# Down-projection adapters in full float32 on tiles of the TensorE array, in a four-stage residual kernel

**Trace summary.** How to read it: one execution, slowest core, us unless ns; L and a number is a source line. 1 busy time by engine, 2 the same in 40 slices (tenths; PEclk the granted TensorE clock), 3 DMA queues, 4 the chain that set the end, 5 groups by cost and what they waited for, 6 DMA issues and landing times.

```text
span 306.5 us, 4791 instructions
## 1 busy us (share of the span) xinstructions
PE 290.6 (95%) x1415; PEld 238.5 (78%) x1415; DVE 171.7 (56%) x282; ACT 130.7 (43%) x218; POOL 90.6 (30%) x156
## 2 busy tenths in 40 slices
PE   8859999979979999999999999999999999999994
PEld 3538788858768888888888888888888888888893
DVE  3996985946657575433455335874375433452252
ACT  2777465864624343432443422733053432341132
POOL 0260090012492795412222012000465452220000
PEclk9999999999999999999999999999999999999999
DMA  6954231210135455343232334032565344300003
GB/s 171 406 226 148 65 113 66 86 35 34 28 115 177 134 190 161 127 137 122 94 127 73 132 137 126 14 106 68 161 199 173 117 137 134 128 12 0 2 34 137
DMA packets 22964, 35.63 MB, mean 116 GB/s; under 512 B 4068, under 2 KB 12388, under 8 KB 22948
## 3 DMA queue, kind: packets, MB, share of 16 engines
q1 hardware_dynamic: 21844, 35.09, 34.9%
q10 hardware_dynamic: 1104, 0.35, 0.5%
HBM read 32.29 MB, written 2.10 MB: 112 GB/s over the span
## 4 chain that ended last, share of the span: by engine, by line
PE 82%; DVE 10%; SPq 2%; ACT 2%; issue 1%; DMA 1%; DVEq 0%; ACTq 0%
PE ps L367 22%; PE ps L369 22%; PE ps L368 22%; PE ps L506 3%; DVE w1q L993 3%; DVE y_lo L893 2%; SPq L309 2%; PE ps L565 2%; PE ps L537 2%; PE ps L535 2%; PE ps L378 2%; PE ps L479 1%; PE ps L394 1%; DVE w_lo L893 1%; ACT w1q L688 1%
## 5 line engine op out<-in xcount | busy, mean ns | idle before, releaser
L367 PE MATMUL ps<-y_hi,wgu_hi 128*128 128x512 f32 x176 | 69.4, 395 | 0.0
L369 PE MATMUL ps<-y_hi,wgu_lo 128*128 128x512 f32 x176 | 69.4, 394 | 0.0
L368 PE MATMUL ps<-y_lo,wgu_hi 128*128 128x512 f32 x176 | 69.2, 393 | 0.0
L1263 POOL CAST ad<-adr 128x64 fp32r<-128x64 f32 (+1 forms) x22 | 9.1, 416 | 145.6 <-PE ps L369 123.3
L1099 DVE TENSOR_TENSOR act<-silu_g,ps 128x512 f32<-128x512 f32 x22 | 15.1, 686 | 60.8 <-PE ps L506 60.8
L673 ACT ACTIVATE act_hi<-act 128x512 fp32r<-128x512 f32 x22 | 13.9, 633 | 64.1 <-DVE act L1099 64.1
L369 PEld LDWEIGHTS ps<-y_hi,wgu_lo 128*128 128x128 f32 x176 | 33.0, 188 | 7.9
L368 PEld LDWEIGHTS ps<-y_lo,wgu_hi 128*128 128x128 f32 x176 | 33.1, 188 | 6.7
L367 PEld LDWEIGHTS ps<-y_hi,wgu_hi 128*128 128x128 f32 x176 | 33.0, 188 | 6.5
L367 PE MATMUL ps<-act_hi,wd_hi 128*128 128x512 f32 x88 | 34.4, 391 | 0.0
L368 PE MATMUL ps<-act_lo,wd_hi 128*128 128x512 f32 x88 | 34.4, 391 | 0.0
(11 more groups left out here) (158 smaller groups left out, 524.5 us busy)
## 6 DMA issues: line engine op xcount, KB each, us to landing
wgu<-wgu_dram SPq DMA_DIRECT2D x22, 512.0 KB, 3.4
blr<-bgu_dram SPq DMA_DIRECT2D x88, 64.0 KB
wd<-wd_dram SPq DMA_DIRECT2D x22, 256.0 KB, 3.8
w<-w_dram SPq DMA_DIRECT2D x4, 512.0 KB, 8.7
y<-x_dram SPq DMA_DIRECT2D x4, 512.0 KB, 9.2
out_dram<-y SPq DMA_DIRECT2D x7, 256.0 KB, 3.1
bdr<-bd_dram SPq DMA_DIRECT2D x8, 128.0 KB
a3r<-a_dram SPq DMA_DIRECT2D x8, 128.0 KB
```

Of the source, the lines that this page charges most:

```text
L367: nc.tensor.matmul(out, w_hi, r_hi, start=start, stop=False, skip_group_check=True)
L368: nc.tensor.matmul(out, w_hi, r_lo, start=False, stop=False, skip_group_check=True)
L369: return nc.tensor.matmul(out, w_lo, r_hi, start=False, stop=stop, skip_group_check=True)
L1263: copy(ad[:, s, :, 0], ad_raw(j, h))
```

**Old kernel.**

- time, median of 3 runs: 308.3 us (308.04 to 308.31)
- the profiled execution's own time: 308.48 us
- its span, first to last instruction: 306.5 us, granted TensorE clock 1.000
- TensorE matmul busy: 290.6 us (95%), 1415 instructions
- TensorE weight load busy: 238.5 us (78%)
- VectorE, ScalarE, GpSimd busy: 171.7, 130.7, 90.6 us (56%, 43%, 30%)
- DMA: 35.63 MB, mean 116 GB/s
- chain of work that ended last: 82% TensorE, 10% VectorE

**Reference program.**

```python
def lora_add(base, inp, A, B):
    Ab = A[layer_idx][lora_indices]
    Bb = B[layer_idx][lora_indices]
    t = jnp.einsum('bri,bni->bnr', Ab, inp)          # ranks: 16 per token
    return base + jnp.einsum('bor,bnr->bno', Bb, t) * SCALE   # SCALE = 0.5
gate = lora_add(jnp.einsum('bnh,fh->bnf', x, W_gate), x, A_gate, B_gate)
up = lora_add(jnp.einsum('bnh,fh->bnf', x, W_up), x, A_up, B_up)
act = jax.nn.silu(gate) * up                          # F = 1376 features, padded to 11 blocks of 128
down = lora_add(jnp.einsum('bnf,hf->bnh', act, W_down), act, A_down, B_down)
# x = x + down, then the fourth layer: another rank-16 pair per batch (A, B of L3)
```

**Modification.** The ranks of the down adapter are computed by plain float32 products, one per batch: 128 rows, 16 weight columns and 128 tokens each, each on its own 32-column tile of the array, so that the four batches' ranks land on partitions 0, 32, 64 and 96. They read `act` itself, not its two parts. GpSimd makes one copy of a block's weights where it made three, and VectorE's subtraction is gone. ScalarE copies the ranks out with the scale 0.5 in four small instructions. The second factor is loaded as it is (16 rows per batch, no stacked copies), and `down_lora` becomes 16 float32 products of 16 rows, 128 weight columns and 128 tokens on row tiles, in four turns; in each turn the four batches' products go to four different PSUM banks, and between turns TensorE waits for its own last product. VectorE's next write into `act` also waits for the down projection that last used the buffer.

```diff
-        ad = sb("ad", [P, 2, HB, G4, R], F32R, at=region + 28 * KB)
+        ad = sb("ad", [P, 2, HB, R], at=region + 28 * KB)
-        bdr = sb("bdr", [P, 2, D])
-        bd = sb("bd", [P, 4, D], F32R)
+        bd = sb("bd", [P, 2, D])
+        td2 = sb("td2", [P, 2, BT])
@@ SyncE
+            def load_bd(b):
+                row = (b % HB) * 2 * R
+                sp.dma_start(bd[row:row + R, b // HB],
+                             t["bd"][bass.ds(adapter2(b), 1)].rearrange("a r n -> (a r) n")).then_inc(ld_bd, 16)
...
-                    sp.dma_start(grouped(bdr[:, b // 2], b % 2),
-                                 repeated(t["bd"][bass.ds(i2, 1)].rearrange("a r n -> (a r) n"))).then_inc(ld_bd, 16)
@@ TensorE
-            def t_down(q, s, first):
+            def t_down(q, s, first, last_=False):
                 n = 2 * q + s
-                pe.wait_ge(a_ah, n + 1)
-                pe.wait_ge(v_al, n + 1)
+                pe.wait_ge(v_act, n + 1)
                 pe.wait_ge(p_ad, n + 1)
-                pe.wait_ge(v_ad, n + 1)
-                for p in range(2):
-                    cols = slice(p * 2 * BT, (p + 1) * 2 * BT)
-                    out = ps[:, TDOWN, cols]
-                    w = ad[:, s, 2 * p:2 * p + 2].rearrange("p b g r -> p (b g r)")
-                    nc.tensor.matmul(out, w, act_hi[:, s, cols], start=(first and p == 0), stop=False,
-                                     skip_group_check=True)
-                    last = nc.tensor.matmul(out, w, act_lo[:, s, cols], start=False, stop=False,
-                                            skip_group_check=True)
+                for b in range(HB):
+                    row = b * 2 * R
+                    last = nc.tensor.matmul(ps[row:row + R, TDOWN, b * BT:(b + 1) * BT], ad[:, s, b],
+                                            act[:, s, b * BT:(b + 1) * BT], start=first, stop=last_,
+                                            skip_group_check=True, tile_position=(0, row))
                 return last
...
             def down(q, s, first=False):
                 n = 2 * q + s
+                pe.wait_ge(a_ah, n + 1)
+                pe.wait_ge(v_al, n + 1)
...
             def down_lora(h):
-                pe.wait_ge(p_bd, 2 * (h + 1))
-                pe.wait_ge(v_tl, 3 + 2 * h)
-                for o in range(KC):
-                    for p in range(2):
-                        cols = slice(p * 2 * BT, (p + 1) * 2 * BT)
-                        last = nc.tensor.matmul(ps[:, DOWN + o, cols], bd[:, 2 * h + p, o * P:(o + 1) * P], td[:, cols],
-                                                start=False, stop=(p == 1), skip_group_check=True)
-                    last.then_inc(s_dn, 1)
+                pe.wait_ge(ld_bd, 16 * NB)
+                pe.wait_ge(a_td, h + 1)
+                for turn in range(KC):
+                    if turn > 0:
+                        pe.wait_ge(s_turn, (KC - 1) * h + turn)
+                    for o in range(KC):
+                        b = (o - turn) % HB
+                        rows = slice(b * 2 * R, b * 2 * R + R)
+                        last = nc.tensor.matmul(ps[:, DOWN + o, b * BT:(b + 1) * BT], bd[rows, h, o * P:(o + 1) * P],
+                                                td2[rows, h], start=False, stop=(turn == KC - 1),
+                                                skip_group_check=True, tile_position=(b * 2 * R, 0))
+                        if turn == KC - 1:
+                            last.then_inc(s_dn, 1)
+                        elif o == KC - 1:
+                            last.then_inc(s_turn, 1)
@@ ScalarE, end of each half
-                ranks_hi(3 + 2 * h)
+                act_e.wait_ge(s_td, h + 1)
+                for b in range(HB):
+                    rows = slice(b * 2 * R, b * 2 * R + R)
+                    last = nc.scalar.activation(td2[rows, h], ps[rows, TDOWN, b * BT:(b + 1) * BT], ACT.Copy, scale=0.5)
+                last.then_inc(a_td, 1)
@@ VectorE
-            def split_ad(q, s, j, h):
-                dve.wait_ge(p_ad, 2 * q + s + 1)
-                TT(ad[:, s, :, 1], ad_raw(j, h), ad[:, s, :, 0].bitcast(F32), ALU.subtract).then_inc(v_ad, 1)
...
             def act_up(q, s):
...
+                    dve.wait_ge(s_d, n - 1)
                 TT(act[:, s], silu_g[:, s], ps[:, UP], ALU.mult).then_inc(v_act, 1)
...
-                ranks_stacked(3 + 2 * h, s_td, h + 1, TDOWN, 1.0)
@@ GpSimd
-                copy(ad[:, s, :, 0], ad_raw(j, h))
-                copy(ad[:, s, :, 2], ad_raw(j, h))
-                copy(ad[:, s, :, 3], ad_raw(j, h)).then_inc(p_ad, 1)
+                copy(ad[:, s].rearrange("p b r -> p (b r)"), ad_raw(j, h)).then_inc(p_ad, 1)
...
-                    stack_b(0, 0, bd, bdr, ld_bd, p_bd)
-                    stack_b(0, 1, bd, bdr, ld_bd, p_bd)
```

More of the change, by code:

```diff
@@ L174, in program @@
         ld_t, st_out = [sem("ld_tg"), sem("ld_tu")], sem("st_out")
-        s_delta, s_hlog, s_ght, s_w1t = (sem(n) for n in ("s_delta", "s_hlog", "s_ght", "s_w1t"))
+        s_delta, s_hlog, s_ght, s_w1t, s_turn = (sem(n) for n in ("s_delta", "s_hlog", "s_ght", "s_w1t", "s_turn"))
         s_l0 = [sem("s_l0_0"), sem("s_l0_1")]
@@ L180, in program @@
             sem(n) for n in ("s_ta", "s_g", "s_u", "s_d", "s_td", "s_dn", "s_t3", "s_o3"))
-        a_dc, a_es, a_exp, a_yh, a_w0, a_b0, a_gh, a_w1t = (
-            sem(n) for n in ("a_dc", "a_es", "a_exp", "a_yh", "a_w0", "a_b0", "a_gh", "a_w1t"))
+        a_td, a_dc, a_es, a_exp, a_yh, a_w0, a_b0, a_gh, a_w1t = (
+            sem(n) for n in ("a_td", "a_dc", "a_es", "a_exp", "a_yh", "a_w0", "a_b0", "a_gh", "a_w1t"))
         a_th, a_silu, a_ah, a_wg, a_wd, a_bl = (sem(n) for n in ("a_th", "a_silu", "a_ah", "a_wg", "a_wd", "a_bl"))
@@ L190, in program @@
             sem(n) for n in ("v_step", "a_step", "a_n", "a_q", "v_idle", "a_ident", "a_dn", "v_dn", "a_out"))
[L191 to L195, removed]
+        v_tm, v_tl, v_act, v_al, v_wg, v_wd, v_bl, v_out = (
+            sem(n) for n in ("v_tm", "v_tl", "v_act", "v_al", "v_wg", "v_wd", "v_bl", "v_out"))
+        p_chain, p_w0, p_one, p_y, p_ag, p_ad, p_a3, p_b3 = (
+            sem(n) for n in ("p_chain", "p_w0", "p_one", "p_y", "p_ag", "p_ad", "p_a3", "p_b3"))
         def by_group(v, o):
@@ L268, in load_b3, with load_a3 @@
                 sp.dma_start(b3r[:, b], t["b3"][bass.ds(i3, 1)].rearrange("a p n -> (a p) n")).then_inc(ld_b3, 16)
-            def load_bd_a3(h):
+            def load_bd(b):
+                row = (b % HB) * 2 * R
+                sp.dma_start(bd[row:row + R, b // HB],
+                             t["bd"][bass.ds(adapter2(b), 1)].rearrange("a r n -> (a r) n")).then_inc(ld_bd, 16)
+            def load_a3(h):
                 if h == 1:
-                    sp.wait_ge(p_bd, 2)
                     sp.wait_ge(p_a3, 2)
                 for b in range(HB):
-                    i2 = adapter2(HB * h + b)
                     i3 = adapter3(HB * h + b)
-                    sp.dma_start(grouped(bdr[:, b // 2], b % 2),
-                                 repeated(t["bd"][bass.ds(i2, 1)].rearrange("a r n -> (a r) n"))).then_inc(ld_bd, 16)
                     sp.dma_start(grouped(a3r[:, b // 2], b % 2),
@@ L319, in _ @@
                 load_ad(b)
-            load_bd_a3(0)
+            for b in range(NB):
+                load_bd(b)
+            load_a3(0)
             for b in range(NB):
@@ L337, in _ @@
                 if h == 1:
-                    load_bd_a3(1)
+                    load_a3(1)
                 with sp.Fori(0, 3) as i:
@@ L523, in up, with down @@
                 gate_or_up(1, UP, s, h, s_u)
-            def t_down(q, s, first):
+            def t_down(q, s, first, last_=False):
+                n = 2 * q + s
+                pe.wait_ge(v_act, n + 1)
+                pe.wait_ge(p_ad, n + 1)
+                for b in range(HB):
[3 more added lines that the diff above has]
+                                            skip_group_check=True, tile_position=(0, row))
+                return last
+            def down(q, s, first=False):
                 n = 2 * q + s
@@ L528, in t_down @@
                 pe.wait_ge(v_al, n + 1)
-                pe.wait_ge(p_ad, n + 1)
-                pe.wait_ge(v_ad, n + 1)
-                for p in range(2):
-                    cols = slice(p * 2 * BT, (p + 1) * 2 * BT)
-                    out = ps[:, TDOWN, cols]
-                    w = ad[:, s, 2 * p:2 * p + 2].rearrange("p b g r -> p (b g r)")
-                    nc.tensor.matmul(out, w, act_hi[:, s, cols], start=(first and p == 0), stop=False,
-                                     skip_group_check=True)
-                    last = nc.tensor.matmul(out, w, act_lo[:, s, cols], start=False, stop=False,
-                                            skip_group_check=True)
-                return last
-            def down(q, s, first=False):
-                n = 2 * q + s
                 pe.wait_ge(a_wd, n + 1)
@@ L608, in out_three @@
```

(33 more changed lines are left out.)

**Effect.** The kernel now needs 1.8% more time.

The changed kernel takes 313.91 us (median of 4 runs: 312.27, 312.55, 315.28 and 315.30), the kernel before 308.27 us: ratio 1.0183, 95% interval 1.0116 to 1.0249, so it is slower, by 1.2 to 2.5%. The other 4.4 us of the 6.9 us between the two spans come behind that point.

The account below looks back on a forecast made before the run. TensorE was taken to bound the kernel where the change acts; +3.5 us for t_down, +4 us for down_lora and +0.5 us at the end summed to +8 us, 316 us. The forecast was 315 us, range 306 to 326 us.

Parts of the forecast that it names:

- The sum of +8 us: Whole kernel: t_down +3.5 us, down_lora +4 us and the end +0.5 us together give +8 us, or 316 us.
- TensorE bounds the stage, so the copies removed elsewhere free nothing: Blocks: TensorE runs without a gap, so copies, subtraction and smaller loads taken away free no time on the path.
- A float32 product of 128 columns costs 0.23 us alone: TensorE: a float32 product of 128 tokens takes about 0.23 us, four in series 0.9 us.
- the tiles start in order, so that each product overlaps only one instruction of the one before: Tiled products: each next one overlaps one of its two instructions, so four take about 0.55 us.
- strongest way to a faster kernel: Four tiles truly run together: t_down about 0.3 us (-4 us), down_lora 1 us more each time, about 306 us; faster 0.17.
- A change between whole and tiled array costs 0.1 us per block: t_down in each block: emptying the array when it changes between whole and tiled costs an estimated 0.1 us.
- `t_down` was put at 0.65 us: t_down in each block: from 0.49 to about 0.65 us, +0.16 us by 22, +3.5 us.
- `down_lora` at 3.0 us: down_lora, twice: four turns of about 0.55 us and 0.2 us of waiting, 3.0 us; +2.0 us each, +4 us.
- +0.5 us at the end, as the four banks come free together: End of kernel: banks come free in the last turn, so casts and subtractions start late against the products, +0.5 us.

**Why the prediction was right, and which of its sizes were off.**

The prediction was 315 us (306 to 326), slower; measured were 313.91 us. Direction and range held. The sum of +8 us did not: the change itself costs about 4 us (3.9 us by the executions whose clock held up, 4.2 us by the stretches that it touches), and the nearness of 313.9 us to 315 us is in part luck: 1.6 us of it are due to two executions in which the clock fell.

**The main cause.** The change trades dense float32r products for float32 products on tiles, on the engine that bounds the kernel, and the second factor pays most: `down_lora` grew from 0.96 to 2.40 us, in both halves, 2.9 us of 4.2 us. It has four turns; each of the first three takes 0.59 us, of which 0.28 us are a wait for the turn's own last product. With one turn left of four, which leaves out three quarters of the product, the kernel took 309.01 us, 3.3 us less than the 312.28 us of the changed kernel where the clock held up. The share of the waits alone is read from the trace; no run takes them away alone. The other 1.3 us are `t_down`: 0.06 us more in each of 22 blocks. The turns are there because products on different row tiles must not write one bank at once; the Trainium skill says so (TensorEngine Tiling (Array Packing), Gotcha 1: PSUM Pressure: different row tiles cannot access the same PSUM bank simultaneously). No run here shows what would happen otherwise.

**TensorE bounds the stage, so the copies removed elsewhere free nothing: right.** GpSimd fell from 90.6 to 55.9 us and VectorE from 171.7 to 161.1 us of busy time, DMA from 35.63 to 34.86 MB, and the time rose.

**A float32 product of 128 columns costs 0.23 us alone: right.** With all four products of a block on one tile, eight instructions took 0.98 us to the next product, 0.11 us apart (the group's 1.05 us less one duration of 0.27 us, over seven), so 0.22 us for the two instructions of a product, and the kernel took 326.73 us.

**That the tiles start in order, so that each product overlaps only one instruction of the one before: wrong.** The prediction gave four products on four tiles 0.55 us by it. With `t_down` done twice in every block the kernel took 317.33 us, 5.05 us more than 312.28 us, or 0.23 us per set: four products take the time of one. The Trainium skill says the same (TensorEngine Tiling (Array Packing), Key Properties: tiles operate independently, weight loads and matmuls in parallel), and the trace agrees: eight instructions of 0.28 us end within 0.41 us. The prediction named this case as its strongest way to a faster kernel, about 306 us, and gave `t_down` 0.3 us and `down_lora` 1 us more in it; they measured 0.55 us and 1.44 us more, so the tiles ran together and the kernel was slower all the same.

**A change between whole and tiled array costs 0.1 us per block: too small.** What `t_down` costs beyond its products is 0.32 us, 7 us in 22 blocks: 0.10 us on entering, 0.11 us inside the stretch of 0.34 us beyond the 0.23 us of products, and 0.11 us on leaving. The estimate was a part of the 0.17 us by which an instruction's duration exceeds its distance, counted once. The Trainium skill has a rule for this (TensorEngine Tiling (Array Packing), Key Properties: switching the tiling mode drains TensorE), and the weight load's idle time "issue 4.7 us" ahead of the first down product of each block, 0.21 us each, agrees with it. But the 0.11 us on leaving are not proper to tiles: in the kernel before, plain float32 products on the whole array are followed by nearly the same step (0.33 us instead of 0.23 us), while the other 0.2 us are seen only with tiles. No run puts these products in float32 on the whole array in the same place, so how much a change of tiling and a change of number format each cost stays open beyond that. The errors on overlap (0.32 us too much) and on this term (0.22 us too little) partly cancel, which is luck: `t_down` was put at 0.65 us and costs 0.55 us against 0.49 us before, +1.3 us instead of +3.5 us.

**`down_lora` at 3.0 us: mechanism right, size high.** It measured 2.40 us; a turn's products take 0.31 us, not 0.55 us (the same error on overlap), and its wait 0.28 us, not 0.2 us. The sum of 3.0 us also counted four waits, and there are three between four turns. +2.9 us instead of +4 us.

**+0.5 us at the end, as the four banks come free together: not there.** From the second pair of the fourth layer's products to the end it is 11.85 us, before 11.90 us. ScalarE's casts start at 301.29 us, 0.08 us behind the first of those products, and TensorE first needs a cast part at 303.21 us, 1.9 us later. Before, they had started 0.53 us ahead of those products (293.83 against 294.36 us); the slack took the delay up.

**The clock.** Nothing in the prediction speaks of it. Two of four executions took 3 us more than the others (315.3 and 312.4 us); the profiled one has the 1.2 GHz level behind two waits of TensorE, of 2.77 and 2.07 us, and fell 2.5 us behind there, ahead of its first `t_down`. With dummy products in these waits all four executions took 312.1 to 312.5 us. But the three other variants of the changed kernel have no dummy products and show one slower execution in 18 (311.6 us against 309.0 us), so the four prove little for the dummy products. The kernel before waits 2.6 and 2.1 us at the same places, and none of its 17 executions took over 308.82 us. Whether the change made the falls more frequent stays open; their cost lies outside what it touches.

**What to carry to other kernels.**

On an engine that is busy without a gap, count what an edit does to that engine's own instructions, and give work taken off the other engines no credit. Products on separate column tiles do run together (four for the time of one, 0.23 us here), but a group of them among dense float32r products cost 0.32 us besides, however many it held (four or eight): that speaks for many tiled products in one place, and against four at a time between dense ones 22 times. Between turns that wait for the engine's own last product 0.28 us went by, nearly as much as the eight weight loads of a turn; whether other work of the same tiling between the turns would hide it, no run here shows.

**What the runs showed of the hardware.**

- A float32 product on TensorE is two instructions (176 for 88 products), each at about two cycles per column: 0.11 us apart for 128 columns on one tile at 2.4 GHz, 0.11 us for 136 columns on the whole array.
- The first float32r product behind float32 ones takes a step of 0.33 us on the whole array and 0.34 us behind tiles, where the ordinary step is 0.23 us.
- Weight loads on separate column tiles overlap as well: the eight loads of one `t_down`, 94 ns each, span 0.13 us on four tiles and 0.77 us on one.
- On four row tiles of 16 rows and 128 weight columns the loads overlap less: a turn's eight weight loads of 182 ns span 0.31 us.
- The clock fell to 1.2 GHz at waits of 2.8 and 2.1 us in one execution, and stayed at 2.4 GHz behind waits of 2.6 and 2.1 us at the same places in another.
